# Sorting batches 1 to 3 by expert through memory, and weaving the next batch's logits and dispatch into the combine

**Profiler page.** One profiled execution on the slowest core, in us unless ns is written; L12 is line 12 of the kernel. 1 busy time (PEld: TensorE's weight loads), 2 busy tenths in 40 slices (PEclk: granted clock), 3 DMA queues, 4 the chain that ended last, 5 costly groups with the idle time before them and its releaser, 6 DMA issues.

```text
span 264.0 us, 4778 instructions
## 1 busy us (share of the span) xinstructions
PE 239.0 (91%) x1592; PEld 204.2 (77%) x1592; DVE 192.1 (73%) x413; ACT 134.7 (51%) x237; POOL 64.7 (25%) x82
## 2 busy tenths in 40 slices
PE   0899899757999899999998999999998999999895
PEld 0699657546899878777997878688998788788674
DVE  1566778978477976797569785994779766965752
ACT  2855467105776644109694560157766460157740
POOL 2102476977111011133011020222110110331100
PEclk9999959979999999999999999999999999999999
DMA  4996000200000000100000001000000001000001
GB/s 117 394 263 230 2 0 0 82 0 0 0 4 1 2 0 2 40 0 4 1 0 0 2 2 40 0 0 0 0 0 0 0 0 40 1 2 0 0 1 42
DMA packets 10706, 8.41 MB, mean 32 GB/s; under 512 B 5136, under 2 KB 9536, under 8 KB 10688
## 3 DMA queue, kind: packets, MB, share of 16 engines
q1 hardware_dynamic: 10256, 8.18, 10.1%
q10 hardware_dynamic: 432, 0.00, 0.1%
HBM read 7.13 MB, written 1.05 MB: 31 GB/s over the span
## 4 chain that ended last, share of the span: by engine, by line
PE 56%; DVE 17%; issue 10%; ACT 8%; POOL 5%; DMA 2%; DVEq 1%; ACTq 0%; POOLq 0%
PE bank L979 49%; ACT lg L442 3%; PE bank L1120 3%; DVE esum L757 3%; DVE act L646 2%; POOL w_lo L323 2%; DVE act_lo L604 2%; DVE lg L703 2%; DMA x_all<-in_x 2%; ACT L392 1%; DVE disp L734 1%; DVE xc L636 1%; ACT G L433 1%; ACT L425 1%; PE bank L1029 1%
## 5 line engine op out<-in xcount | busy, mean ns | idle before, releaser
L734 DVE TENSOR_TENSOR disp<-lg,bank 128x1024 f32<-128x1024 f32 x16 | 19.4, 1215 | 19.7 <-PE bank L979 19.7
L979 PEld LDWEIGHTS bank<-G,disp 128*128 128x128 f32 x256 | 30.2, 192 | 3.7 <-issue 2.5
L979 PE MATMUL bank<-G,disp 128*128 128x65 f32 x256 | 30.8, 274 | 2.1 <-ACT G L433 1.3
L425 ACT ACTIVATE disp<-disp 128x1024 f32<-128x1024 f32 x16 | 16.9, 1058 | 25.7 <-DVE disp L734 25.5
L703 DVE TENSOR_SCALAR_CACHE_REDUCE lg<-bank,columns 128x512 f32<-128x512 f32 x32 | 23.3, 745 | 8.7 <-PE bank L979 8.7
L979 PE MATMUL bank<-mu_hi,xT_hi 128*128 128x512 f32 x64 | 27.4, 429 | 1.1 <-DVE lg L703 0.5
L290 POOL TENSOR_TENSOR slot_diag<-ident,columns 128x512 fp32r<-128x512 f32 x16 | 16.8, 1048 | 38.6 <-DVE columns L719 38.6
L979 PE MATMUL bank<-mu_lo,xT_hi 128*128 128x512 f32 x64 | 26.0, 407 | 0.0
L979 PE MATMUL bank<-mu_hi,xT_lo 128*128 128x512 f32 x64 | 26.0, 406 | 0.0
L284 POOL TENSOR_TENSOR hid<-hid,b_bc 128x512 f32<-128x512 f32 x8 | 10.2, 1278 | 53.6 <-DVE hid L747 53.6
L979 PE MATMUL bank<-ctxT_hi,act_hi 128*128 128x256 f32 x64 | 18.7, 292 | 3.3 <-DVE act_lo L604 2.4
(11 more groups left out here) (129 smaller groups left out, 616.8 us busy)
## 6 DMA issues: line engine op xcount, KB each, us to landing
lg<-in_L_ffn_mu SPq DMA_DIRECT2D x4, 512.0 KB, 7.2
x_all<-in_x SPq DMA_DIRECT2D x4, 256.0 KB, 4.3
staging<-in_ctx SPq DMA_DIRECT2D x4, 256.0 KB, 5.5
G<-in_L_ffn_W SPq DMA_DIRECT2D x2, 512.0 KB, 11.2
disp<-in_L_ffn_W SPq DMA_DIRECT2D x1, 1024.0 KB, 6.9
out_x<-x_all SPq DMA_DIRECT2D x8, 128.0 KB, 1.7
b_bc<-in_L_ffn_b SPq DMA_DIRECT2D x1, 512.0 KB, 3.6
gam<-in_L_ffn_gamma SPq DMA_DIRECT2D x1, 128.0 KB, 7.9
```

The lines of the kernel that those rows point to most:

```text
L425: ac.activation(part, part, ACT.Exp).then_inc(ac_D, 1)
L734: dv.tensor_tensor(disp[:, c % 2, :, :], lg[:, :, c * CW:(c + 1) * CW], used(4 + c % 2).unsqueeze(1).to_broadcast([P, NT, CW]), ALU.add).t ...
L979: return pe.matmul(out_ap, lhsT, rhs, start=start, stop=stop, skip_group_check=True)
```

**Old kernel.**

| What | Value |
|---|---|
| time, median of 3 runs | 265.14 us (264.87 to 265.58) |
| the profiled execution: its time, its span | 265.82 us, 264.0 us |
| TensorE (PE) busy | 239.0 us, 91% of the span, 1592 matmuls |
| VectorE (DVE) busy | 192.1 us, 73% |
| ScalarE (ACT) busy | 134.7 us, 51% |
| GpSimd (POOL) busy | 64.7 us, 25% |
| mean granted TensorE clock | 0.981 of full speed |
| DMA | 8.41 MB, mean 32 GB/s |

**Reference program.**

```python
# x (4,256,256), ids (4,256), ctx (4,256,256); mu (256,16,128), W1 (16,256,64), W2 (16,64,256)
def experts(h, ids):
    expert_ids = minimum(clip(ids, 0, 12499) // 3125, 3)
    out = 0
    for e in range(4):
        a = silu(h @ ctx[e].T) * (h @ ctx[e].T)
        out = where(expert_ids == e, a @ ctx[e].T, out)
    return out

x = x + tanh(g_xattn) * experts(layernorm(x), ids)
x_ln = layernorm(layernorm(x)) * gamma + beta
logits   = einsum('bnd,des->bnes', l2norm(x_ln) * scale, l2norm(mu))
dispatch = softmax(logits, axis=n)
combine  = softmax(logits, axis=(e, s))
slot_in  = einsum('bnd,bnes->besd', x_ln, dispatch)
h        = gelu(slot_in @ W1 + b1)
out      = combine @ (h @ W2 + b2)
x = x + tanh(g_ffn) * out
```

**Change tried.** Batch 0 keeps the old form of the expert layer. For batches 1 to 3 the kernel computes for each token its place in a list sorted by expert, in which each expert's part is rounded up to whole tiles of 128 (6 tiles of tokens become NS = 9). GpSimd scatters the normalized rows by these places to `h_rows` in device memory, which was filled with zeros; one load brings the nine tiles back, and each goes through one expert alone, whose column offset TensorE reads from a register. The results are stored to `y_rows` and gathered back in token order. This work is spread over batch 0's logits and dispatch. After that batch b+1's logits and dispatch stand between the combine steps of batch b; `lg` is doubled, T1 and the shift have one PSUM bank each instead of two, the DVE's half of the cT copies goes to ACT, and the means and variances come from `bn_stats`.

The core of the diff:

```diff
+
+    RT = TT - NT
+    NS = RT + E - 1
...
+        h_rows = nc.dram_tensor("h_rows", [NS * P, D], F32, kind="Internal").ap()
+        y_rows = nc.dram_tensor("y_rows", [NS * P, D], F32, kind="Internal").ap()
...
+        T1_BANK = 2
+        T3_BANK = (6, 7, 2, 3, 6, 7, 6, 7)
+        Q_BANK = (5, 3, 5, 3)
+        OUT_BANK, ST_BANK = 4, 6
...
+            sp.wait_ge(pl_const, 8)
+            sp.dma_start(h_rows.rearrange("(t p) d -> p t d", p=P),
+                         as_f32(esum_parts[:, :, :]).rearrange("p t d -> p (t d)").unsqueeze(1).to_broadcast([P, NS, D])
+                         ).then_inc(st_fill, 16)
...
+            sp.wait_ge(st_h, 16 * RT)
+            sp.dma_start(h_srt, h_rows.rearrange("(t p) d -> p t d", p=P)).then_inc(ld_h, 16)
+            for t in range(NS):
+                sp.wait_ge(ac_sy, t + 1)
+                sp.dma_start(y_rows[t * P:(t + 1) * P, :], y_srt[:, t % 2, :]).then_inc(st_y[t % 2], 16)
...
+            def scatter_step(j):
+                pool.wait_ge(dv_sort, SORTED)
+                pool.wait_ge(st_fill, 16)
+                pool.wait_ge(dv_hn, NT + j + 1)
+                pool.indirect_dma_start(
+                    out=h_rows, out_offset=bass.IndirectOffsetOnAxis(ap=place_i[:, j:j + 1], axis=0),
+                    in_=h_nat[:, j, :], in_offset=None).then_inc(st_h, 16)
+
+            def gather_step(b):
+                for j in range(NT * (b - 1), NT * b):
+                    pool.indirect_dma_start(
+                        out=y_nat[:, j, :], out_offset=None,
+                        in_=y_rows, in_offset=bass.IndirectOffsetOnAxis(ap=place_i[:, j:j + 1], axis=0)).then_inc(ld_y[b], 16)
...
+            pool.memset(G[:, :, :, H:H + 1], 1.0).then_inc(pl_ones, 1)
+            slot_diag_step(0, 1)
+            slot_diag_step(0, 2)
+            slot_diag_step(0, 3)
+            for i in range(2):
+                pool.wait_ge(st_y[i], 16 * ((NS + 1 - i) // 2))
+            for b in range(1, B):
+                gather_step(b)
+            pool.wait_ge(ld_b1, 16)
+            hidden_bias(0, 0)
...
+            def members():
+
+                dv.wait_ge(pl_const, 2)
+                dv.wait_ge(ld_ids, 16)
+                dv.tensor_copy(ids_f, ids_raw).then_inc(dv_sort, 1)
+                dv.wait_ge(dv_sort, 1)
+                for e in range(1, E):
+                    dv.tensor_scalar(ge[:, e, :], ids_f, e * PER_EXPERT, None, ALU.is_ge).then_inc(dv_sort, 1)
+                dv.wait_ge(dv_sort, 4)
+                dv.tensor_tensor(member[:, :, :], ge[:, 0:E, :], ge[:, 1:E + 1, :], ALU.subtract).then_inc(dv_sort, 1)
+
+            def sort_places():
+
+                rank = used(RANK_BANK, E * (RT + 1)).rearrange("p (e t) -> p e t", t=RT + 1)
+                dv.wait_ge(pe_rank, 1)
...
+            def stats1(tiles):
+                for j in tiles:
+                    dv.bn_stats(st1[:, j, :], x_all[:, j, :]).then_inc(dv_st1, 1)
+                for j in tiles:
+                    dv.wait_ge(dv_st1, j + 1)
+                    dv.bn_aggr(mv1[:, j, :], st1[:, j, :]).then_inc(dv_mv1, 1)
+
+            def norm1(j, rows):
+                dv.wait_ge(dv_mv1, j + 1)
+                dv.wait_ge(pl_rstd1, 2 if j < NT else 4)
+                dv.tensor_scalar(rows, x_all[:, j, :], mv1[:, j, 0:1], rstd1[:, 1, j:j + 1],
+                                 ALU.subtract, ALU.mult).then_inc(dv_hn, 1)
...
+            def sorted_slot(k):
+
+                if k < NS:
+                    t = k
+                    dv.wait_ge(ac_sh, t + 1)
+                    half = slice((t % 2) * N, (t % 2 + 1) * N)
+                    split_lo(hT_lo[:, half], used(SH_BANK, N), hT_hi[:, half]).then_inc(dv_sh, 1)
+                if 0 <= k - 1 < NS:
+                    t = k - 1
+                    dv.wait_ge(ac_ssilu, t + 1)
+                    dv.tensor_tensor(act_s[:, t % 2, :], used(SU_BANK, F), act_s[:, t % 2, :], ALU.mult).then_inc(dv_sact, 1)
+                if 0 <= k - 2 < NS:
+                    t = k - 2
+                    dv.wait_ge(ac_sa, t + 1)
+                    split_lo(act_lo[:, t % 2, 0:N], used(SA_BANK, N), act_hi[:, t % 2, 0:N]).then_inc(dv_sa, 1)
+
+            def gathered(b):
+                dv.wait_ge(ld_y[b], 16 * NT)
+                for j in range(b * NT, (b + 1) * NT):
+                    dv.tensor_tensor(x_all[:, j, :], x_all[:, j, :], y_nat[:, j - NT, :], ALU.add).then_inc(dv_x1, 1)
+
+            def stats2(b):
                 for nt in range(NT):
-                    dv.wait_ge(dv_mean1, nth(a, NT, nt))
-                    dv.tensor_scalar(xc[:, nt, :], token_tile(a, nt), mean1[:, nt:nt + 1], None,
-                                     ALU.subtract).then_inc(dv_xc1, 1)
...
+            for b in range(B):
+                nb = b + 1
+                if b > 0:
+                    hidden_scale(b, 3)
+                    esum_step(b, 0)
+                    esum_step(b, 1)
+                if nb < B:
+                    logits(nb, 0)
+                    logits(nb, 1)
+                    pair_step(nb, 0)
+                Q_step(b, 0)
+                Q_step(b, 1)
                 esum_step(b, 2)
+                if nb < B:
+                    logits(nb, 2)
+                    logits(nb, 3)
+                    pair_step(nb, 1)
+                    max_s(nb, 0)
                 esum_step(b, 3)
-                if a is not None:
-                    act_step(a, 2)
-                    act_step(a, 3)
-                    add_y(a, 0)
-                    act_lo_step(a, 2)
-                    add_y(a, 1)
-                    act_lo_step(a, 3)
-                cT_step(b, 1)
-                if a is not None:
-                    add_y(a, 2)
-                cT_step(b, 3)
-                if a is not None:
-                    add_y(a, 3)
-                Q_step(b, 0)
-                if a is not None:
-                    centre2(a)
-                cT_step(b, 5)
-                Q_step(b, 1)
                 esum_split(b)
-                cT_step(b, 7)
-                if a is not None:
-                    x_ln_step(a)
                 Q_step(b, 2)
-                if a is not None:
-                    ssg_step(a)
+                Q_step(b, 3)
                 Zn_step(b)
-                Q_step(b, 3)
-                if a is not None:
-                    xT_step(a)
+                if nb < B:
+                    if nb + 1 < B:
+                        gathered(nb + 1)
+                        stats2(nb + 1)
+                    logits(nb, 4)
+                    logits(nb, 5)
+                    pair_step(nb, 2)
+                    max_s(nb, 1)
+                    if nb + 1 < B:
+                        x_ln_step(nb + 1)
+                    sub_step(nb, 0)
...
+            def rank_step():
+
+
+                rank = used(RANK_BANK, E * (RT + 1)).rearrange("p (e t) -> p e t", t=RT + 1)
+                pe.wait_ge(dv_sort, MEMBER)
+                pe.wait_ge(pl_const, 3)
+                pe.wait_ge(pl_ident, 2)
+                for t in range(RT):
+                    mm(rank[:, :, t + 1:RT + 1], ones[:, :], member[:, :, NT + t:NT + t + 1].to_broadcast([P, E, RT - t]),
+                       t == 0, False)
+                mm(rank[:, :, 0:RT], upper[:, :], member[:, :, NT:TT], False, True).then_inc(pe_rank, 1)
...
+            def sorted_slot(k, expert):
+
+                if k < NS:
+                    t = k
+                    if t == 0:
+                        pe.wait_ge(ld_h, 16)
+                        pe.wait_ge(dv_x1, E * NT)
+                    after(pe, dv_sh, t)
+                    for i in range(DK):
+                        last = pe.transpose(bank[SH_BANK][:, i * P:(i + 1) * P], h_srt[:, t, i * P:(i + 1) * P], ident[:, :])
+                    last.then_inc(pe_sh, 1)
+                if 0 <= k - 1 < NS:
+                    t = k - 1
+                    pe.wait_ge(ac_sh, t + 1)
+                    pe.wait_ge(dv_sh, t + 1)
+                    after(pe, dv_sact, t)
+                    if t == 0:
+                        pe.wait_ge(dv_act, E)
+                    for i in range(DK):
+                        tok = slice((t % 2) * N + i * P, (t % 2) * N + (i + 1) * P)
+                        last = mm_split(used(SU_BANK, F), (hT_hi[:, tok], hT_lo[:, tok]),
+                                        (ctxT_hi[:, i, bass.ds(expert[t], F)], ctxT_lo[:, i, bass.ds(expert[t], F)]),
+                                        i == 0, i == DK - 1)
+                    last.then_inc(pe_su, 1)
+                if 0 <= k - 2 < NS:
+                    t = k - 2
+                    pe.wait_ge(dv_sact, t + 1)
+                    after(pe, dv_sa, t)
+                    for i in range(2):
+                        last = pe.transpose(bank[SA_BANK][:, i * P:(i + 1) * P], act_s[:, t % 2, i * P:(i + 1) * P], ident[:, :])
+                    last.then_inc(pe_sa, 1)
+                if 0 <= k - 3 < NS:
+                    t = k - 3
```

(173 more changed lines are left out.)

1155 lines of the change are left out of this document (592 added, 563 removed).

**Forecast.** TensorE, 91% busy, was taken to bound the kernel. From 265.1 us, 20.8 us net expert work came off, 8 us was added for the front and 11 us taken off for weaving: 241 us, range 230 to 257 us.

**After the run.** New time over old: 1.037, so slower.

The changed kernel took 275.01 us (median of 4 runs, 274.59 to 275.35) against 265.1 us. The ratio is 1.037, with a 95% interval of 1.035 to 1.039. TensorE did get less to do, and lost more than that in waits.

What follows compares the result with a forecast made beforehand.

Steps and rivals of the forecast that it cites:

- dense expert layer of batches 1 to 3 removed: TensorE, three batches: leaving out 12.5 us of matmuls and 0.44 us of transposes per batch was to save 38.9 us.
- nine sorted tiles added: TensorE: nine tiles, each with 12 matmuls (1.57 us) and four transposes (0.44 us), were to add 18.1 us.
- stop at the front for the round trip and the ranking: Before batch 0's logits: sorted tiles can't start before about 41 us; 8 us charged, also for gathers before batch 0's hidden bias.
- weave and what came with it: Next-batch logits and transposes fill part of each batch's waits, some 4 us per iteration: 11 us gained, less single-bank costs.
- strongest way to be slower: Front stop over 20 us; T1, maximum, slot_diag, shift, subtraction through single banks add 3 us per batch: near 270 us; slower 0.09.

**Why the prediction was wrong.**

The forecast was 241 us, in a range of 230 to 257 us; the kernel took 275.0 us. The forecast's sum had four terms. Measured one at a time they are:

| term | forecast | measured | how |
|---|---|---|---|
| dense expert layer of batches 1 to 3 removed | -38.9 us | -34.9 us | kernel before without it: 230.3 us |
| nine sorted tiles added | +18.1 us | +29.4 us with the next term | changed kernel without sorted work: 245.6 us |
| stop at the front for the round trip and the ranking | +8 us | part of the 29.4 us | with the wait for the round trip alone removed: 7 us less |
| weave and what came with it | -11 us | +15.3 us | 245.6 us against 230.3 us, both without expert work |

265.1 - 34.9 + 29.4 + 15.3 = 274.9 us. The terms add up to the measured time because each is the difference between two kernels on the way from the one before to the changed one; another way could have split them otherwise.

**The main cause is the rewritten, woven schedule. It costs 15.3 us where a gain of 11 us was expected from it.** Without expert work in batches 1 to 3 the old order takes 230.3 us and the new one 245.6 us. That is more than the whole slowdown of 9.9 us. The sorting as such would be worth 34.9 - 29.4 = 5.5 us by the same runs; sorted tiles in the old order were not tried. The 15.3 us belong to the schedule as a whole, with its banks, its copies, its `bn_stats` and batch 0's front, and not to the weaving alone.

**The failed step is the term for weaving.** It was argued that an iteration without its expert layer would last 43.3 us with some 4 us of waits in it, and that the next batch's logits would fill part of them and of the last batch's. The interval was nearly right (44.2 to 45.0 us measured), but it holds only 1.6 to 2.1 us of waits: TensorE is busy for 42.2 of 44.3 us there. The prediction gives no row for its 4 us. The profile before had one to read: its last interval, which has no expert layer, lasts 44.2 us with TensorE busy for 42.2 us. Once batches 1 to 3 have no expert work, filling waits in the three intervals could have won at most 5.6 us in all. It won nothing: over the three together the woven order takes 139.5 us and not 133.5 us, with the same busy time (127.8 and 127.9 us), so the waits grew from 5.6 to 11.7 us.

**Where the 15.3 us lie.** The spans of the two kernels without expert work differ by 14.7 us: 6.7 us before batch 0's first combine product, 6.0 us in the three intervals from there to batch 3's, and 2.0 us behind it. Within the three intervals the differences are +5.8, +1.7 and -1.5 us, but the woven order moves two logits steps (12 matmuls) from the last into the first, so the -1.5 us are no gain: the waits in that interval grow from 2.0 to 4.9 us. Of the 6.7 us about 3 us come from the arrangement of batch 0's front: the maximum over tokens and the shift share one bank, the hidden rows have one bank for two, and GpSimd computes W1's low parts between the first two of the diagonals that the shift needs. With all three undone the kernel without sorted work takes 242.6 us. Its profile shows most of this as matmuls at a higher granted clock in the front (0.94 against 0.90) and little as fewer waits; which of the three counts is open. Computing batch 1's second normalization early changes nothing: 245.2 us, and the same 50.1 us from batch 0 to batch 1. In the woven intervals TensorE waits 2.6 us once for a GELU, 2.1 us in two waits for the low part of the transposed tokens, 1.5 us for the shift's diagonals, and 5.1 us in six waits for which the profile shows no cause; the old order's intervals have none of these but for 0.3 us. No run takes one of them away, so which part of the lists makes the 6 us stays open.

**What the single banks do.** The forecast took something off for them, and its strongest way to be slower, some 270 us, had them cost 3 us a batch and a stop of over 20 us at the front. It had the sign and nearly the size, but neither cause is what was measured. The stop is 8.6 us. With one bank for the maximum (T1), one for the shift, and all copies on ACT, the old order still takes 229.2 us, against 230.3 us: in the old order they cost nothing. In the woven order single banks were not tried against double ones. In batch 0's front, where the maximum and the shift share the same bank, that sharing is one of three things that cost about 3 us together.

**Does the weave overlap anything?** Yes: with TensorE's and VectorE's lists unwoven again, the new kernel without sorted work takes 262.2 us, 16.6 us more. Some 6 us of that are waits and 10 us are the same matmuls in a longer busy time, at a mean granted clock of 0.928 against 0.949. But this is won against lists of the new kernel's own making: TensorE then waits 10.7 us for GELUs that come behind four copies, 5.3 us when woven, and not at all in the old order. The old lists with single banks run at 44 us a batch without hiding anything behind another batch.

**The sorted work** was priced at 18.1 us of TensorE and 8 us of front, and costs 29.4 us. TensorE's busy time rises by 227.9 - 205.2 = 22.7 us and its waits by 6.9 us. Part of the excess over 18.1 us is the pace: right after the stop the transposes of two sorted tiles and the first six of their products run at the lower clock. The stop itself was foreseen in kind: the first sorted tile starts at 46.9 us (41 us was the estimate), and with the wait for the scatter taken away the kernel takes 267.7 to 268.4 us, 7 us less. Putting batch 0's first logits ahead of the sorted tiles gave 271.2 us, so the order at the front is worth 3.8 us.

**The dense layer** was overpriced by 4 us, and not because it had filled waits: TensorE's waits are 25.0 us with it and 25.2 us without it in batches 1 to 3. Its busy time falls by 35.6 us, 12.8 us before batch 0's first combine product and 12.0 and 10.8 us in the next two intervals, where 13.0 us a batch were forecast. The price was read from a row in which 24 matmuls last 3.13 us, and that length includes the last one's way through the pipeline. They are issued 0.12 us apart, so 96 of them and the transposes come to 96 x 0.12 + 0.44 = 12.0 us. Where only 10.8 us were saved, the granted clock is 0.96 without the layer and 1.00 with it.

**The clock.** The mean granted TensorE clock is 0.93 after against 0.981 before. In the 8 us in which TensorE stands still for the rows, the granted clock is 0.50 (1.2 GHz), and it is back at 1.00 (2.4 GHz) from 57 us on. In between the columns go through at half the pace: the same 256-column product follows its predecessor after 0.21 us at that level and after 0.12 us at the upper one. The Trainium skill, page "TensorE: Matmul & The Clock Gate", section "What's actually happening", says that the throttled state is the default and that activity releases it. The trace agrees for the rise, which comes after TensorE has taken up its matmuls again at 49 us. The fall is less clear. Here the granted clock is 0.50 from 37 us on, while TensorE works on products of one column until 38.3 us. In the run without the wait for the round trip it is 1.00 until TensorE stops at 36.7 us, and 0.50 from 37 to 50 us. So the low clock can't be put down to the stop for the rows alone.

**What to carry to other kernels.**

Before giving a reordering credit for filling waits, read the busy time of the engine in the stretch as it will be after the other half of the change; what is left idle there (here 5.6 us over three batches) is the most that filling waits can win. A schedule rewritten as a whole brings its own waits, so measure it with the changed work left out, on both sides, before it is joined with a real saving. When a new order moves work across the points at which two profiles are cut, compare waits and busy time over the sum of the pieces, since a piece alone can look like a gain. A round trip through memory should begin while the bounding engine still has other work in its list: here the stop of 8.6 us cost 7 us.

**What the runs showed of the hardware that was not expected.**

- Six scatters of 128 rows of 1 KB took GpSimd 7.6 us to issue (from 32.25 to 39.84 us), one every 1.27 us, each landing 2.4 us after its issue. The Trainium skill, page "DMA: Bandwidth & Descriptors", section "Anatomy of one DMA — SWDGE (gpsimd) path", gives some 2.0 us as the fixed part of such a transfer; the 2.4 us measured here for the whole of one fit that.
- With the load back long landed, TensorE still stopped for 4.0 us ahead of the first sorted tile, where its list reads nine values into registers. That this is the price of the nine reads, about 0.45 us each, is an estimate from that one gap. The kernel without all sorted work, which has neither these reads nor the sorted tiles, has no such stop; no run leaves out the reads alone.
- Halving the PSUM banks for the maximum (T1) and the shift and moving half of the 32 copies of the combine weights (cT) from VectorE to ACT left the time of the unwoven kernel without expert work at 229.2 us, against 230.3 us.
- The same 100 matmuls behind batch 3's first combine product kept TensorE busy for 12.5 us at a granted clock of 0.96 and for 14.1 us at 0.90, with the same instructions in that stretch of both executions.
